# Five engine orders and the bank plan of a two-block transformer kernel, made anew

### What is the reference?

```python
def reference(L0_attn_X, ...):
    x = L0_attn_X                                   # 32 sequences of 256 tokens, 128 wide
    mod = (_silu(L0_c) @ L0_wmod).reshape(L0_c.shape[0], 6, 1, -1)
    sa, ca, ga, sb, cb, gb = (mod[:, 0], ..., mod[:, 5])    # ga, gb: at least 0.25 in size
    h = _layernorm(x, axis=-1) * (1 + ca) + sa
    x = x + ga * _L0_attn_ref(h, ...)               # one head, softmax
    h = _layernorm(x, axis=-1) * (1 + cb) + sb
    x = x + gb * _L0_ffn_ref(h, ...)                # silu(gate) * up, down; blockwise FP4 rounding; 352 wide
    mod = (_silu(L1_c) @ L1_wmod).reshape(L1_c.shape[0], 6, 1, -1)
    ...                                             # sa .. gb as above
    h = _layernorm(x, axis=-1) * (1 + ca) + sa
    x = x + ga * _L1_attn_ref(h, ...)               # 16 heads of 8, causal softmax
    h = _layernorm(x, axis=-1) * (1 + cb) + sb
    x = x + gb * _L1_ffn_ref(h, ...)                # top 2 of 4 open experts, 704 wide
    return x
```

### Which lines change?

All five orders are written anew, and with them `USES`. The turn is cut at another place of its ring on each engine, which is why most leads grow by one: what stood in the first half of a turn with lead n now stands in the second half of the turn before with lead n + 1. Beside this, entries change places with their neighbours. On GpSimd the additions of a group's four blocks and the statistics now come in the order 1, 2, statistics of pass 1, 3, statistics of pass 4, and then 0 of the next group, in front of `modulate4` and `route`. The bodies of the entries are the same. The lines of `USES` (of the same form as before) are left out here.

```diff
--- before.py
+++ after.py
...
 def sp_order(do):
 
-    do(0, "read"), do(0, "weights", 0), do(0, "blocks", 0), do(0, "weights", 1), do(0, "weights", 2), do(0, "weights", 3)
-    do(2, "store_q"), do(0, "weights", 4), do(0, "blocks", 1), do(2, "store_k"), do(1, "turn_att"), do(0, "weights", 5)
-    do(0, "blocks", 2), do(2, "stack"), do(0, "weights", 6), do(0, "weights", 7), do(1, "store3"), do(0, "blocks", 3)
-    do(0, "weights", 8), do(2, "stack_v"), do(0, "weights", 9), do(0, "weights", 10), do(2, "load3"), do(0, "weights", 11)
-    do(2, "stack_max"), do(2, "load4"), do(4, "load2"), do(5, "load1")
+    do(0, "read"), do(3, "load2"), do(0, "weights", 0), do(0, "blocks", 0), do(0, "weights", 1), do(0, "weights", 2)
+    do(0, "blocks", 1), do(0, "weights", 3), do(0, "weights", 4), do(2, "store_q"), do(2, "store_k"), do(0, "blocks", 2)
+    do(1, "turn_att"), do(0, "weights", 5), do(2, "stack"), do(1, "load4"), do(0, "weights", 6), do(0, "weights", 7)
+    do(2, "load3"), do(1, "store3"), do(0, "weights", 8), do(2, "stack_v"), do(0, "blocks", 3), do(0, "weights", 9)
+    do(0, "weights", 10), do(2, "stack_max"), do(5, "load1"), do(0, "weights", 11)
 
 
 def pool_order(do):
 
-    do(4, "stats1"), do(0, "add_rows", 0), do(1, "stats4"), do(1, "modulate4"), do(1, "route"), do(1, "scatter")
-    do(3, "stats3"), do(1, "table"), do(4, "stats2"), do(0, "add_rows", 1), do(0, "add_rows", 2), do(0, "add_rows", 3)
+    do(4, "stats2"), do(0, "add_rows", 1), do(0, "add_rows", 2), do(5, "stats1"), do(0, "add_rows", 3), do(2, "stats4")
+    do(1, "add_rows", 0), do(2, "modulate4"), do(2, "route"), do(2, "scatter"), do(4, "stats3"), do(2, "table")
 
 
 def act_order(do):
 
-    do(0, "gate", 2), do(0, "lift", 1), do(3, "gate0", 3), do(4, "norm1"), do(4, "turn1"), do(0, "gate", 3)
-    do(2, "value1"), do(0, "gate", 4), do(1, "norm4"), do(0, "gate", 5), do(4, "query0"), do(4, "key0"), do(0, "lift", 2)
-    do(1, "turn4"), do(1, "logits"), do(3, "turn_h", 0), do(3, "turn_h", 1), do(4, "scores0", 0), do(0, "gate", 6)
-    do(2, "carry"), do(1, "ranks_out"), do(3, "turn_h", 2), do(3, "turn_h", 3), do(2, "turn_max"), do(4, "scores0", 1)
-    do(0, "gate", 7), do(0, "lift", 3), do(4, "probs0", 0), do(4, "probs0", 1), do(0, "gate", 8), do(0, "gate", 9)
-    do(3, "norm3"), do(0, "gate", 10), do(3, "turn3"), do(2, "rows", 0), do(2, "rows", 1), do(2, "rows", 2)
-    do(0, "gate", 11), do(4, "norm2"), do(2, "weigh", 0), do(2, "rows", 3), do(2, "weigh", 1), do(2, "rows", 4)
-    do(2, "rows", 5), do(3, "key1"), do(3, "query1"), do(4, "turn2"), do(1, "lift", 0), do(2, "weigh", 2)
-    do(4, "gate0", 0), do(4, "gate0", 1), do(2, "weigh", 3), do(1, "gate", 0), do(1, "gate", 1), do(4, "gate0", 2)
-    do(2, "turn_att")
+    do(1, "gate", 1), do(1, "gate", 2), do(1, "lift", 1), do(5, "norm1"), do(5, "turn1"), do(3, "value1"), do(1, "gate", 3)
+    do(5, "key0"), do(2, "norm4"), do(5, "query0"), do(1, "gate", 4), do(2, "turn4"), do(1, "lift", 2), do(1, "gate", 5)
+    do(2, "logits"), do(5, "scores0", 0), do(4, "turn_h", 0), do(4, "turn_h", 1), do(1, "gate", 6), do(4, "turn_h", 2)
+    do(4, "turn_h", 3), do(2, "ranks_out"), do(5, "scores0", 1), do(3, "carry"), do(5, "probs0", 0), do(3, "turn_max")
+    do(5, "probs0", 1), do(1, "lift", 3), do(1, "gate", 7), do(1, "gate", 8), do(1, "gate", 9), do(4, "norm3")
+    do(1, "gate", 10), do(4, "turn3"), do(3, "rows", 0), do(3, "rows", 1), do(1, "gate", 11), do(3, "rows", 2)
+    do(5, "norm2"), do(3, "weigh", 0), do(3, "rows", 3), do(3, "weigh", 1), do(3, "rows", 4), do(3, "rows", 5)
+    do(4, "query1"), do(5, "turn2"), do(4, "key1"), do(5, "gate0", 0), do(5, "gate0", 1), do(2, "lift", 0)
+    do(3, "weigh", 2), do(3, "weigh", 3), do(5, "gate0", 2), do(3, "turn_att"), do(2, "gate", 0), do(5, "gate0", 3)
 
 
 def dve_order(do):
 
-    do(4, "stats1"), do(3, "up0", 0), do(3, "up0", 1), do(3, "quantise_h", 0, 0), do(1, "turn_out", 2)
-    do(1, "turn_out", 3), do(0, "times", 0), do(3, "quantise_h", 0, 1), do(0, "times", 1), do(0, "times", 2)
-    do(3, "quantise_h", 0, 2), do(0, "lift", 1), do(3, "up0", 2), do(0, "weigh_rows", 0), do(3, "up0", 3)
-    do(3, "quantise_h", 1, 0), do(1, "add3"), do(1, "stats4"), do(0, "times", 3), do(0, "times", 4)
-    do(3, "quantise_h", 1, 1), do(3, "quantise_h", 1, 2), do(0, "lift", 2), do(4, "value0"), do(1, "logits")
-    do(0, "times", 5), do(4, "scores0", 0), do(2, "maxima", 0), do(2, "maxima", 1), do(0, "swish", 6), do(2, "maxima", 2)
-    do(0, "times", 6), do(2, "maxima", 3), do(2, "maxima", 4), do(2, "maxima", 5), do(4, "scores0", 1), do(3, "down0")
-    do(2, "turn_max"), do(3, "stats3"), do(0, "lift", 3), do(0, "weigh_rows", 1), do(0, "times", 7), do(0, "times", 8)
-    do(4, "out0"), do(0, "times", 9), do(4, "stats2"), do(0, "weigh_rows", 2), do(2, "cover", 0), do(0, "times", 10)
-    do(0, "swish", 11), do(0, "times", 11), do(4, "modulate2"), do(4, "quantise_x", 0), do(2, "turn_out", 0)
-    do(4, "quantise_x", 1), do(4, "quantise_x", 2), do(2, "cover", 1), do(2, "turn_out", 1), do(3, "key1"), do(3, "query1")
-    do(1, "lift", 0), do(0, "weigh_rows", 3)
+    do(0, "times", 3), do(3, "quantise_h", 1, 2), do(0, "times", 4), do(0, "times", 5), do(1, "logits"), do(4, "value0")
+    do(4, "scores0", 0), do(0, "lift", 2), do(2, "maxima", 0), do(2, "maxima", 1), do(0, "swish", 6), do(2, "maxima", 2)
+    do(2, "maxima", 3), do(0, "times", 6), do(2, "maxima", 4), do(4, "scores0", 1), do(2, "maxima", 5), do(3, "down0")
+    do(2, "turn_max"), do(0, "weigh_rows", 1), do(0, "lift", 3), do(3, "stats3"), do(0, "times", 7), do(4, "out0")
+    do(0, "times", 8), do(0, "times", 9), do(4, "stats2"), do(5, "stats1"), do(0, "weigh_rows", 2), do(0, "times", 10)
+    do(2, "cover", 0), do(0, "swish", 11), do(0, "times", 11), do(4, "modulate2"), do(4, "quantise_x", 0)
+    do(4, "quantise_x", 1), do(4, "quantise_x", 2), do(2, "cover", 1), do(3, "query1"), do(0, "weigh_rows", 3)
+    do(2, "turn_out", 0), do(2, "turn_out", 1), do(3, "key1"), do(4, "up0", 0), do(4, "up0", 1), do(4, "quantise_h", 0, 0)
+    do(1, "lift", 0), do(2, "turn_out", 2), do(2, "turn_out", 3), do(4, "quantise_h", 0, 1), do(4, "quantise_h", 0, 2)
+    do(1, "times", 0), do(1, "times", 1), do(4, "up0", 2), do(4, "up0", 3), do(1, "lift", 1), do(4, "quantise_h", 1, 0)
+    do(1, "times", 2), do(2, "add3"), do(2, "stats4"), do(4, "quantise_h", 1, 1), do(1, "weigh_rows", 0)
 
 
 def pe_order(do):
 
-    do(1, "turn_att"), do(0, "up", 1), do(0, "up", 2), do(0, "down", 0), do(3, "up0", 2), do(3, "up0", 3), do(0, "lift", 1)
-    do(3, "gate0", 3), do(0, "down", 1), do(0, "down", 2), do(4, "turn1"), do(2, "value1"), do(4, "value0")
-    do(0, "gate", 3), do(0, "gate", 4), do(0, "up", 3), do(4, "key0"), do(0, "up", 4), do(0, "gate", 5), do(0, "lift", 2)
-    do(4, "query0"), do(0, "down", 3), do(1, "turn4"), do(4, "scores0", 0), do(0, "up", 5), do(1, "logits")
-    do(2, "maxima", 0), do(3, "turn_h", 0), do(3, "turn_h", 1), do(0, "down", 4), do(2, "maxima", 1), do(0, "gate", 6)
-    do(0, "down", 5), do(2, "maxima", 2), do(1, "ranks_in"), do(0, "up", 6), do(2, "maxima", 3), do(3, "turn_h", 2)
-    do(2, "maxima", 4), do(3, "turn_h", 3), do(4, "scores0", 1), do(2, "maxima", 5), do(3, "down0"), do(0, "lift", 3)
-    do(2, "turn_max"), do(0, "gate", 7), do(0, "up", 7), do(0, "gate", 8), do(4, "probs0", 0), do(4, "probs0", 1)
-    do(0, "up", 8), do(0, "gate", 9), do(4, "out0"), do(0, "down", 6), do(0, "up", 9), do(0, "gate", 10), do(3, "turn3")
-    do(2, "rows", 0), do(0, "down", 7), do(2, "rows", 1), do(0, "down", 8), do(2, "rows", 2), do(0, "down", 9)
-    do(0, "gate", 11), do(0, "up", 10), do(0, "up", 11), do(2, "weigh", 0), do(2, "rows", 3), do(2, "turn_out", 0)
-    do(2, "weigh", 1), do(2, "rows", 4), do(0, "down", 10), do(2, "rows", 5), do(3, "key1"), do(2, "turn_out", 1)
-    do(0, "down", 11), do(3, "query1"), do(4, "turn2"), do(1, "lift", 0), do(2, "weigh", 2), do(4, "gate0", 0)
-    do(4, "gate0", 1), do(4, "up0", 0), do(4, "up0", 1), do(2, "weigh", 3), do(1, "gate", 0), do(2, "turn_out", 2)
-    do(2, "turn_out", 3), do(1, "up", 0), do(4, "gate0", 2), do(1, "gate", 1), do(1, "gate", 2)
+    do(0, "gate", 6), do(2, "maxima", 2), do(3, "turn_h", 2), do(2, "maxima", 3), do(3, "turn_h", 3), do(0, "up", 6)
+    do(1, "ranks_in"), do(2, "maxima", 4), do(0, "down", 5), do(4, "scores0", 1), do(2, "maxima", 5), do(3, "down0")
+    do(4, "probs0", 0), do(2, "turn_max"), do(4, "probs0", 1), do(0, "up", 7), do(0, "gate", 7), do(0, "lift", 3)
+    do(0, "gate", 8), do(4, "out0"), do(0, "gate", 9), do(0, "down", 6), do(0, "up", 8), do(0, "up", 9), do(0, "gate", 10)
+    do(3, "turn3"), do(2, "rows", 0), do(0, "down", 7), do(0, "down", 8), do(2, "rows", 1), do(0, "up", 10)
+    do(0, "gate", 11), do(2, "rows", 2), do(0, "up", 11), do(0, "down", 9), do(3, "key1"), do(2, "weigh", 0)
+    do(2, "rows", 3), do(2, "weigh", 1), do(2, "rows", 4), do(0, "down", 10), do(2, "rows", 5), do(3, "query1")
```

(16 more changed lines are left out.)

### What does the profiler show before the change?

One profiled execution on the slowest core, in us unless ns is written; L12 is line 12 of the kernel. 1 busy time (PEld: TensorE's weight loads), 2 busy tenths in 40 slices (PEclk: granted clock), 3 DMA queues, 4 the chain that ended last, 5 costly groups with the idle time before them and its releaser, 6 DMA issues. The chain is left out here.

```text
span 1697.8 us, 38016 instructions
## 1 busy us (share of the span) xinstructions
PE 1443.3 (85%) x11601; PEld 1154.8 (68%) x11601; DVE 1180.4 (70%) x2655; ACT 834.7 (49%) x1690; POOL 770.0 (45%) x1324
## 2 busy tenths in 40 slices
PE   2456777789999999999999999999999989894885
PEld 1333545467777787878787878777777768674775
DVE  5568687678697879787878787878878683541232
ACT  1333646364646474746555565646564636361121
POOL 1000050626364555555454646363746364646543
PEclk7677878788999999999999998999999979897897
DMA  6222233265565657474747473747565555663674
GB/s 208 84 93 97 68 96 94 79 197 183 167 221 165 211 152 228 139 243 130 242 143 228 149 225 130 221 139 218 169 192 188 155 206 163 219 194 116 212 234 155
DMA packets 205052, 286.61 MB, mean 169 GB/s; under 512 B 36544, under 2 KB 167872, under 8 KB 200800
## 3 DMA queue, kind: packets, MB, share of 16 engines
q1 hardware_dynamic: 172048, 246.82, 43.9%
q0 software_dynamic: 25824, 27.35, 7.5%
q10 hardware_dynamic: 7088, 11.29, 1.8%
HBM read 211.06 MB, written 66.72 MB: 164 GB/s over the span
## 5 line engine op out<-in xcount | busy, mean ns | idle before, releaser
L944 POOL DMA_INDIRECT out_x<-ys,blk x134 | 231.3, 1726 | 407.3 <-issue 196.5
L1822 PE MATMUL bank<-xs_hi,wring 128*128 128x256 f32 x804 | 263.0, 327 | 11.5 <-DVE xs_lo L1505 8.4
L1839 PE MATMUL y_ps<-wring,h 128*128 128x128 f32 (+1 forms) x1608 | 256.4, 306 | 9.2 <-DVE h L1527 6.1
L1458 DVE TENSOR_REDUCE mneg<-bank 128x2 f32<-128x512 f32 (+1 forms) x384 | 236.1, 683 | 39.2 <-PE bank L1705 39.0
L1839 PEld LDWEIGHTS y_ps<-wring,h 128*128 128x128 f32 (+1 forms) x1608 | 225.7, 211 | 36.8 <-issue 14.1
L1823 PE MATMUL bank<-xs_hi,wring 128*128 128x256 f32 x804 | 233.7, 291 | 0.0
L1824 PE MATMUL bank<-xs_lo,wring 128*128 128x256 f32 x804 | 233.0, 290 | 0.0
L1131 ACT ACTIVATE arena<-bank 128x512 f32<-128x512 f32 x384 | 196.2, 612 | 40.1 <-PE bank L1705 33.7
L1527 DVE TENSOR_TENSOR h<-tt,bank 128x512 f32<-128x512 f32 x168 | 113.7, 685 | 104.3 <-PE bank L1824 74.7
L1822 PEld LDWEIGHTS bank<-xs_hi,wring 128*128 128x128 f32 x804 | 161.7, 201 | 28.5 <-issue 15.5
L1180 ACT ACTIVATE tt<-bank 128x512 f32<-128x512 f32 x168 | 100.6, 599 | 144.9 <-PE bank L1824 124.7
(11 more groups left out here) (258 smaller groups left out, 3000.0 us busy)
## 6 DMA issues: line engine op xcount, KB each, us to landing
wring<-w_all SPq DMA_DIRECT2D x201, 640.0 KB, 6.6
blk<-queue SPq DMA_DIRECT2D x67, 272.0 KB, 4.9
q_stack<-q_rows SPq DMA_DIRECT2D x16, 1024.0 KB, 7.1
k_stack<-k_rows SPq DMA_DIRECT2D x16, 1024.0 KB, 9.6
rows<-mod_rows SPq DMA_DIRECT2D x32, 384.0 KB, 4.0
q_rows<-qk_halves SPq DMA_DIRECT2D x48, 256.0 KB
k_rows<-qk_halves SPq DMA_DIRECT2D x48, 256.0 KB
w_all<-wring ACTq DMA_DIRECT2D x4, 1536.0 KB, 6.8
```

The source lines that it names most:

```text
L944: send(g.indirect_dma_start(acc, bass.IndirectOffsetOnAxis(ap=blk[:, b, t, IDCOL:IDCOL + 1].bitcast(I32), axis=0), ys[:, b % 2, t, :], Non ...
L1458: frees(v.tensor_reduce(dst, ps.bank(use)[:].rearrange("p (h k) -> p h k", k=P if name[0] == "A" else S), AX, ALU.max, negate=True), use)
L1822: mm(dst[:, at], w_hi[:, w], xs_hi[:, b % 2, :], start=True, stop=False)
L1839: last = mm(y_ps[:, at:at + P], h32[rows_, u % 3, SLOTS * c + P * t:SLOTS * c + P * (t + 1)], wd[rows_, n, P * c:P * (c + 1)], start=j == ...
```

### How fast was the old version?

| | |
|---|---|
| time, median of 3 (lowest, highest) | 1699.84 us (1695.76, 1701.96) |
| profiled execution: time, span | 1699.69 us, 1697.8 us |
| TensorE busy, mean granted clock | 1443.3 us (85%), 0.892 |
| VectorE busy | 1180.4 us (70%) |
| ScalarE busy | 834.7 us (49%) |
| GpSimd busy | 770.0 us (45%) |

### What did the forecast say?

TensorE was taken as the bound in mid-run; shrinking waits, 2.1 us a turn or 32 us in some 15 turns, less over half for new waits, left about 13 us: 1687 us, range 1660 to 1714.

### Did it help?

The kernel now needs 2.2% more time.

The change made the kernel slower. The times are 1740.26 us for the median of four runs (1722.66 to 1759.19), against 1698.43 us for the kernel before (1695.76 to 1701.96); the ratio is 1.022, with a 95% interval of 1.0182 to 1.0258. The profiled execution took 1743.69 us, with a span of 1741.9 us in place of 1697.8.

The account below looks back on a forecast made before the run.

Parts of the forecast that it names:

- GpSimd's order: GpSimd's additions and statistics, nearly the old order read as a ring; GpSimd isn't the bound, so by itself about nothing.
- new waits elsewhere in the denser order: Unspecified new waits in the denser order, expected to eat over half of 32 us, leaving about 13 us.
- the 32 us that it hoped to win: Shrinking two TensorE waits, together 21.3 us in ten turns: 2.1 us a turn over some 15 well filled turns.
- The waits to be removed: TensorE's waits at narrow score products (12.2 us) and first attention's scores (9.1 us), about ten turns; both should shrink.
- The strongest way to the other side: SyncE's block 1 load ahead of weights 3 and 4; gate 3 waiting 2 us a turn gives about 1732 us.
- The tail: End of the run, TensorE busy only 39.39 of 60 us; downs stand farther behind their ups, helping a little.
- The clock: TensorE's granted clock, 0.95 in mid-run; what its idle microseconds cost in clock could be won, no size given.

### Why was the prediction wrong?

**What made the kernel slower.** Two side effects of writing the lists anew, neither of them GpSimd's order. First, VectorE's loop came to stand at a place in its program where its instructions were fetched again at each of the eight jumps back: 84 instruction packets in place of 44, and eight stops of about 6.1 us, with two of the packets inside each, in front of the first entry of its turn, `times 3`, on which TensorE's next down-product hangs. With 62 idle instructions put in front of the loop, and nothing else changed, the stops vanished and the kernel took 1666.0 us, against a median of 1736.8 for the changed kernel's three lower runs. Second, SyncE's load of the modulation rows of pass 2 had been moved behind the reading of the table; VectorE stood 4.2 to 5.1 us a turn for it, and TensorE 1.9 to 2.8 us behind VectorE. With that one entry put back the kernel took 1685.8 us. With both it took 1635.0, against 1698.4 for the kernel before. Undoing the first alone saves 71 us, the second alone 51, and each is more than the whole loss of 38.

**The step that failed** is "I expect new waits elsewhere in the denser order to eat over half: about 13 us are left." Of the 32 us that it hoped to win it gave 19 back for them. TensorE's old waits, at the narrow score products and at the first attention's scores, were 21.3 us in ten turns; the new ones measured 61.4 us between 400 and 1300 us, 38.2 us behind `times 3` and 23.2 us behind the modulation. The first lies in no list: it comes from the place where the loop jumps back. The prediction put no price on where the turn is cut, and the cut moves both the loop's edge and the code in front of it. The second did stand in the diff: the load of the rows directly behind `read`, which waits for the table.

**The waits to be removed** were named rightly. TensorE's 12.2 us at the narrow score products became 1.2, and the 9.1 us at the first attention's scores became 0.0.

**GpSimd's order** gives about nothing, the prediction said. No run changed that order alone; none was needed to account for the loss.

**The strongest way to the other side** was block 1's load in SyncE's queue, which would make gate 3 wait for weights, with an end at 1732 us. The time came near that by luck, as the way was another: SyncE did wait at its block loads for the previous group's additions, 65.9 us in 14 times between 500 and 1200 us, but TensorE hardly waited for weights: 0.4 us between 400 and 1300 us. With the other two costs removed, its waits for weights were 1.2 us in five times between 540 and 1240 us. The queue was the right place to look, and the wrong entry.

**The tail** was to win a little. From TensorE's last product of `turn_max` to the end it took 223.5 us before, 230.3 after and, with both edits, 226.9. It didn't win.

**The clock** was named as part of what could be won and put at nothing in the sum. It is the larger part of why the orders, with the load put back and the loop moved, are worth more than the 32 us that their two waits came to: the granted clock between 540 and 1240 us is then 1.00 where the kernel before had 0.95, a turn lasts 82.7 us in place of 88.7, and TensorE is busy for 54.0 us less with the same 11601 matmuls (1389.3 in place of 1443.3 us), of the 71.4 us by which the span is shorter. The changed kernel shows the other direction: TensorE stood 5.05 us up to 855.99 us and was granted 0.76 between 852 and 858, then 0.67 for the next 6 us. Both are means over stretches at 2.4 and at 1.2 GHz.

### What carries over to other kernels?

In a software-pipelined loop the place where each engine jumps back is part of the schedule. Look at the first instruction of the turn on each engine for idle time whose releaser is "issue", count its repeats against the loop's jumps, and compare the packets of the instruction queues between versions; a few idle instructions in front of the loop are a cheap test. When lists are written anew, go through the queue of loads entry by entry and ask what each now stands behind: one small load behind a blocking read cost 51 us here. A new order that comes out slower may still be the better one: this one, with the load put back and VectorE's loop moved, takes 3.5% less than the kernel before.

### What did the runs show of the hardware?

A jump back can cost nothing or some microseconds, for the same instructions in the same order, by where the loop stands. Four places were seen, by the number of instructions in front of VectorE's loop in the built programs: at 843 and 971 its jumps fetched nothing more (44 packets), at 909 and 910 they fetched 40 packets more in eight jumps, five packets or 41 KB each (0.33 MB by 8). The stop was about 6.1 us in one case, with two packets inside it, and 3.0 us in the other, with one. The Trainium skill says, on the page "Runtime: NRT & Kernel Launch", section "Instruction fetch mechanics", that prefetch is purely sequential, and that a taken branch whose target isn't in the current two-page window forces a fetch of the target page before execution goes on; the traces agree in the packets and the stops. That the place decides whether the target is still held fits the four places, but the bounds between good and bad ones weren't measured.

Waits of TensorE can cost more than their length. The eight waits of about 4.8 us at the down-product add up to 38 us, and taking them away, by moving the loop alone, saved 71. In the profiled executions the span fell by 82.4 us: besides the waits, TensorE's busy time for the same matmuls fell from 1435.4 to 1392.3 us, at a granted clock of 1.00 between 540 and 1240 us in place of 0.94. The shorter waits that came with VectorE's loop moved in the kernel before, 1.4 us a turn and 11.1 us in sum, cost no more than that: 11 us, with the granted clock as it was (0.96 in place of 0.95).
